# Clearing the triangles of the diagonal P tiles on GpSimd instead of VectorE

## The diff under test

The multiplication by the triangle leaves VectorE's loop. GpSimd's loop gets an `affine_select` on the same block, which keeps an element where query index minus key index is at least 0 and writes 0.0 elsewhere. It stands at the same place of the step, ahead of that step's key work and casts, waits for the same semaphore and counts up the same one.

```diff
@@ gpsimd_prog @@
             for it in range(0, 643):
+                if 1 <= it <= 640 and diag_of(it - 1) >= 0:
+
+                    n = it - 1
+                    c0 = 128 * diag_of(n)
+                    g.wait_ge(s_exp, n + 1)
+                    g.affine_select(pt[n % 4][:, c0:c0 + 128], pt[n % 4][:, c0:c0 + 128],
+                                    pattern=[[1, 128]], compare_op=OP.is_ge, fill=0.0,
+                                    base=0, channel_multiplier=-1).then_inc(s_msk, 1)
                 key_part(it)
                 if it % 48 == 20 and 5 + it // 48 < 16:
                     cast_batch(5 + it // 48)
@@ vector_prog @@
             for it in range(0, 644):
-                if 1 <= it <= 640 and diag_of(it - 1) >= 0:
-                    n = it - 1
-                    c0 = 128 * diag_of(n)
-                    v.wait_ge(s_exp, n + 1)
-                    v.tensor_tensor(pt[n % 4][:, c0:c0 + 128], pt[n % 4][:, c0:c0 + 128], tri,
-                                    OP.mult).then_inc(s_msk, 1)
                 if it - 4 in UNIT_END:
                     av_out(unit_of(it - 4))
                 key_part(it)
```

## The computation

```python
q = rope(rmsnorm(layernorm(x) @ wq));  latent = layernorm(x) @ w_kv_down
v = latent @ wv;  k = rmsnorm(concat(rope(latent @ w_k_rope), latent @ w_k_nope))
scores = jnp.einsum('bhqd,bhkd->bhqk', q, k) * scale
scores = jnp.where(tril, scores, finfo.min)          # causal
attn = jax.nn.softmax(scores, axis=-1)
x = x + jnp.einsum('bhqk,bhkd->bhqd', attn, v) @ wo
h = layernorm(x) @ W1.T
x = x + gelu(clip(round(h / 0.1), -32768, 32767) * 0.1) @ W2.T
```

## Baseline

| what | value |
|---|---|
| time, median of 3 runs | 3022.8 us |
| the profiled execution's own time | 3023.18 us |
| its span, slowest core | 3021.6 us |
| TensorE (PE) busy | 2799.5 us, 93% |
| VectorE (DVE) busy | 1008.6 us, 33% |
| ScalarE (ACT) busy | 747.8 us, 25% |
| GpSimd (POOL) busy | 228.2 us, 8% |
| attention stretch, 474 to 1012 us: busy PE, DVE, ACT, POOL | 444.8, 340.0, 400.9, 185.8 us |

### Profiler output for the unedited kernel

The page is one execution under the profiler, slowest core; times in us unless marked ns, Lnnn a source line. Parts: engine busy times, 40 slices in busy tenths (PEclk is TensorE's granted clock), DMA queues, the critical chain, the costliest instruction groups (busy, mean ns, idle before and its releaser), DMA issues.

```text
span 3021.6 us, 43570 instructions; the slowest of 8 cores (3013.9 to 3021.6 us)
## 1 busy us (share of the span) xinstructions
PE 2799.5 (93%) x15104; PEld 1359.5 (45%) x15104; DVE 1008.6 (33%) x2486; ACT 747.8 (25%) x1624; POOL 228.2 (8%) x369
## 2 busy tenths in 40 slices
PE   3779976888888999999999999999999999999999
PEld 1334433545555544444444444444444444444444
DVE  4443546676764344433100233100233000333000
ACT  2332324777678411111000111000111000111000
POOL 0000113444341000000000000000000000000000
PEclk9999998999999999999999999999999999999999
DMA  8366983989889643554676544666545666545663
GB/s 197 84 105 86 124 105 43 99 99 112 99 99 153 157 151 140 174 154 154 176 193 184 166 152 152 181 195 181 166 152 164 181 181 181 167 153 167 179 186 103
DMA packets 109841, 445.47 MB, mean 147 GB/s; under 512 B 13632, under 2 KB 13888, under 8 KB 101440
## 3 DMA queue, kind: packets, MB, share of 16 engines
q1 hardware_dynamic: 90432, 335.72, 36.6%
q0 software_dynamic: 9984, 90.19, 24.7%
q10 hardware_dynamic: 9216, 16.78, 2.3%
HBM read 499.25 MB, written 100.66 MB: 199 GB/s over the span
## 4 chain that ended last, share of the span: by engine, by line
PE 78%; DVE 6%; ACT 6%; issue 4%; POOL 2%; DVEq 2%; DMA 1%; ACTq 0%; SPq 0%; POOLq 0%
PE b L1049 29%; PE b L1021 29%; PE b L974 7%; PE b L843 4%; ACT pt L783 3%; PE b L931 2%; ACT sqj L766 1%; PE b L948 1%; PE b L878 1%; PE b L829 1%; DMA xa<-x 1%; PE b L867 1%; DVE bn L495 1%; DVE qn L556 1%; DVE rt L464 1%
## 5 line engine op out<-in xcount | busy, mean ns | idle before, releaser
L1049 PE MATMUL b<-wr,act 128*128 128x512 bf16 x4096 | 884.7, 379 | 0.0
L1021 PE MATMUL b<-qT,wr 128*128 128x512 bf16 x4032 | 870.9, 379 | 0.0
L1049 PEld LDWEIGHTS b<-wr,act 128*128 128x128 bf16 x4096 | 400.8, 98 | 483.3
L1021 PEld LDWEIGHTS b<-qT,wr 128*128 128x128 bf16 x4032 | 394.5, 98 | 475.5
L800 ACT ACTIVATE act<-t 128x512 bf16<-128x512 f32 x256 | 161.2, 630 | 1382.8 <-DVE t L695 1382.8
L783 ACT ACTIVATE pt<-b,nb 128x512 bf16<-128x512 f32 (+3 forms) x640 | 372.0, 621 | 109.5 <-PE b L931 101.7
L690 DVE TENSOR_SCALAR t<-b 128x512 f32<-128x512 f32 x256 | 177.0, 691 | 555.0 <-PE b L1021 555.0
L712 DVE TENSOR_TENSOR xr<-b,xr 128x512 f32<-128x512 f32 x64 | 44.3, 691 | 838.1 <-PE b L1049 838.1
L931 PE MATMUL b<-qT,kT 128*128 128x512 bf16 (+3 forms) x640 | 223.3, 351 | 41.0 <-ACT pt L783 30.3
L843 PE MATMUL b<-wq,ln1T 128*128 128x512 bf16 x1024 | 244.3, 394 | 0.0
L948 PE MATMUL b<-v,pt 128*128 128x129 bf16 x2176 | 228.6, 222 | 2.2 <-DVE pt L646 1.4
(11 more groups left out here) (119 smaller groups left out, 1475.1 us busy)
## 6 DMA issues: line engine op xcount, KB each, us to landing
wr<-w2b SPq DMA_DIRECT2D x256, 512.0 KB, 4.1
wr<-w1b SPq DMA_DIRECT2D x252, 512.0 KB, 3.9
w1b<-w1p POOLq DMA_DIRECT2D x64, 512.0 KB, 29.8
w2b<-w2p POOLq DMA_DIRECT2D x64, 512.0 KB, 26.1
xa<-x SPq DMA_DIRECT2D x16, 1024.0 KB, 9.6
xd<-x SPq DMA_DIRECT2D x16, 1024.0 KB, 5.5
x2s<-xd SPq DMA_DIRECT2D x16, 1024.0 KB, 4.2
xr<-x2s SPq DMA_DIRECT2D x64, 256.0 KB, 6.5
```

The lines of the kernel that those rows point to most:

```text
L1021: mm = t.matmul(bank[4 * (tb % 2) + fc % 4], wt[:, dc * 128:(dc + 1) * 128], qT[:, dc, tb * 512:(tb + 1) * 512], start=(dc == 0), stop=(dc ...
L1049: return t.matmul(bank[b0 + tcl], act[:, col, tcl * 128:(tcl + 1) * 128], wt[:, fs * 512:(fs + 1) * 512], start=(fc == 0), stop=(fc == 63))
```

## Measured

The kernel now needs 0.88% more time.

| | before | after |
|---|---|---|
| time, median of 4 runs each | 3023.5 us | 3049.6 us |
| ratio | | 1.0088, 95% interval 1.0068 to 1.0108 |
| the profiled execution's own time | 3023.18 us | 3049.43 us |
| its span, slowest core | 3021.6 us | 3047.9 us |
| attention loop, first to last product of P with V, mean of 8 cores | 530.1 us | 554.9 us |

The kernel became 26 us slower; by the loop's length on each core, averaged over the eight, the loop alone grew by 24.7 us.

A forecast was written before the change was run, and what follows sets the result against it. It took TensorE, busy 445 of 538 us in attention and waiting mostly for VectorE, as the bound. A 15 us gain and 10 us price summed to -5 us: 3017 us, range 2999 to 3040 us.

The forecast's parts named there:

- a gain of 15 us on VectorE: Attention stretch: relieving VectorE of the clearing saves 40% of TensorE's 37.0 us of waits for ktokb, qT and kT, 15 us.
- a price of 10 us in GpSimd's queue: Attention loop, GpSimd's queue: late masks make TensorE wait 9 us behind weight-cast batches, and wo loads may add 1 us.
- the five batches at steps 20, 68, 164, 356 and 500: Eight weight casts each, right before four diagonal steps: first mask about 4.3 us late, TensorE waits 1.8 us, 9 us in all.
- the loads of wo: Loads in GpSimd's queue in the attention loop, said to add perhaps 1 us to the price.
- the slack that was subtracted: About 2.5 us, three steps, between a P tile and its product, set against late masks on GpSimd.
- mostly hidden: GpSimd's power, 1.05 us each, said to be mostly hidden in the about 2.5 us between a P tile and its product.
- The rival: GpSimd's waits for VectorE and late masks feed each other: 0.5 us per 64 key tiles plus 10 us, 3065 us; no own chance.
- the loss in the loop reaches the end of the kernel: After the attention loop: TensorE holds later stages in order, so the loop's net change, forecast as -5 us, reaches the end.

## Afterwards

### Why the prediction was wrong

It forecast 3017 us, 5 to 6 us faster, from a gain of 15 us on VectorE and a price of 10 us in GpSimd's queue; the kernel took 3049.6 us instead of 3023.5, 26 us slower. The main cause of the measured outcome: the masks (the clearings of the diagonal blocks) now stand in GpSimd's queue behind batches of eight DMA issues that hold it for 4.0 us each, and TensorE runs dry while it waits for them. With the issues spread one per step, and all masks left on GpSimd, the changed kernel took 3017.85 and 3019.45 us, 31 us less. The same spreading in the kernel before, where no mask stands behind a batch, saved 4 us (ratio 0.9987, 0.9976 to 0.9998). The difference, about 27 us, is as large as the whole loss; by the loop's mean length it is 22.5 of 24.7 us.

**The engine and the place were right, the price was not.** The prediction named the five batches at steps 20, 68, 164, 356 and 500, right before four diagonal steps, and the loads of wo, the output weights. TensorE's six waits of about 3 us and more for a mask lie there; the next longest is 2.2 us. It priced the batches at 1.8 us each and the loads at 1 us, 10 us in all. They measured 3.47, 4.04, 3.02, 2.99, 3.02 and 3.04 us, 19.6 us.

**The step that failed is the slack that was subtracted.** The prediction let the mask end 4.3 us late and took off 2.5 us, three mean steps of 0.84 us between a tile and its product. That holds only if the batch begins when the exponential ends. In fact TensorE had 0.96, 0.41, 1.44, 1.44 and 1.44 us of work left when the five batches began, 1.14 us in the mean; from a batch's start to the product it took 4.45 us, and the difference is the 3.31 us that TensorE waited in the mean. The slack itself was there: from the exponential to the moment when TensorE ran dry it was 2.3 us in the mean. But 1.2 us of it were gone before the batch, mostly because GpSimd was still at a key tile's root, the power that the prediction called mostly hidden. At the first batch the exponential was done at 500.40 us; GpSimd waited for VectorE's sum until 502.03 and took its root until 503.45; then the batch held the mask until 507.38, and TensorE ran dry at 504.37. At the wo loads, four issues held GpSimd for 3.11 us and TensorE had 0.53 us left.

**The clock was left out of the sum.** After such a stall the granted clock was at 0.50, the lower of its two levels (1.2 GHz; 556 to 560 us, and a stretch at each of the other five), while with the issues spread it was 1.00 from 552 to 560 us. TensorE was busy 450.0 us instead of 440.8 in the loop with the same 3770 matmuls, 9.2 us more. The Trainium skill says in "Perfetto Trace Analysis", section Matmul Optimizations, that the matmul engine scales its power with utilization and that matmuls should therefore run back to back; this trace agrees, with those 9.2 us.

**The gain was sized too high.** The prediction let VectorE's relief save 40% of TensorE's 37.0 us of waits for transposes and evictions, 15 us. With no clearing done anywhere the kernel took 3012.9 us beside 3024.1, 11 us less by the medians (ratio 0.9945, 0.9910 to 0.9979), and 31.6 of the 37.0 us were still there. That run puts the most that relieving VectorE can give at about 11 us, and only 5.4 of them come from those waits. In the changed kernel the three waits fell to 18.1 us, but that isn't relief alone: where, with the issues spread, 79 masks went back to VectorE and the waits for pt, the P tile, fell from 24 to 2 us, the wait for ktokb, the key tile to be transposed, rose from 3.0 to 15.5 us. TensorE had merely stood earlier for something else. With the issues spread in both kernels nothing of a gain is left: the loop took 526.6 us with the masks on GpSimd and 524.4 with them on VectorE.

**The rival was partly right.** The prediction's way to a slower time, 3065 us, was that GpSimd's waits for VectorE and the late masks feed each other, 0.5 us in each of 64 key tiles. Waits of this kind are there: 17.6 of the 38.6 us for pt are 18 waits for masks that stand right behind a root, although in some of them the root itself waited for nothing and the mask was late by the root's own 1.4 us. Taking nearly all of them away (the 79 masks nearest behind a root back on VectorE, issues spread) brought only 3 to 5 us. Taking the root two steps later instead cost 9 us more than the changed kernel (3058.5 us), since the keys' transposes then waited 36.1 us for ktokb.

**The ledger.** By the two profiled cores, from the first to the last product of P with V: waits for pt +37.2 us, clock +9.2 us, the three waits for VectorE -18.9 us, smaller waits together -3.5 us, makes +24.0 us; the loop grew by 23.1 us on these two, by 24.7 us in the mean of the eight. That the loss in the loop reaches the end of the kernel, as the prediction had it, is borne out by the 26 us. The affine_select itself, 354 ns for 269, is not among the main causes: with the issues spread the kernel took 3018 to 3019 us with all 256 of them.

### What to carry to other kernels

Before work that another engine waits for is moved to a queue with room, look at the longest thing in that queue and at what it waits for, not at its busy share: GpSimd was busy for a third of the loop, and eight DMA issues in a row still held the masks for 4 us. Break such runs of issues up first (31 us here once the masks stood behind them, 4 us before), then move the work; and price the gain by leaving the work out, which put it here at some 11 us. Slack is read at the place where the wait will fall, from the timeline, and from the moment when the long thing begins, not from the moment when the data is ready. A stall of TensorE counts with the clock that it loses. The fastest of these kernels that does all the work, 3012.9 and 3014.5 us, has the issues spread and the masks shared between the two engines.

### What the runs showed of the hardware that was not expected

A DMA issue is not free for the engine that makes it: each held GpSimd for 0.5 us, eight of them 3.98 us, though no data passed through it. The four larger loads of wo held it for 3.11 us, 0.8 us each. The Trainium skill has GpSimd as the place where software generates such a DMA's descriptors ("GPSIMD Engine Reference", section 4, When to use GPSIMD); the trace agrees in that each issue takes GpSimd's time, with 0.5 us for one.

GpSimd can also hold up VectorE at times. The timeline of the changed kernel shows VectorE's small sum, 218 ns in the median, take as long as GpSimd's square beside it:

```profile
517.92 1.08 POOL L436 TENSOR_TENSOR ksq<-ktokb 128x512 f32<-128x512 bf16 x1
518.01 1.06 DVE L476 TENSOR_TENSOR ktokb<-rt,rt 128x64 bf16<-128x64 f32 x1
```

The Trainium skill's "SBUF — State Buffer", section "SBUF: two separate sides", tells of a port pair that the two engines share and that the one that starts first holds for its whole instruction, also where a VectorE instruction has two inputs in SBUF and GpSimd's reads SBUF; these two lines agree, as VectorE's ends 0.07 us behind GpSimd's. No run here took this apart, and it wasn't needed for the 26 us.
